# Nine key-stacking copies per pass issued from ScalarE's queue instead of SyncE's

### What does this kernel compute?

```python
x = x + 0.5 * _L0_ffn_ref(_layernorm(x), ...)
x = x + _L0_attn_ref(_layernorm(x), W, b)
x = x + 0.5 * _L0_ffn_ref(_layernorm(x), ...)
x = x + 0.5 * _L1_ffn_ref(_layernorm(x), ...)     # the layer of the change
x = x + _L1_attn_ref(_layernorm(x), Wq, Wk, Wv, P)
x = x + 0.5 * _L1_ffn_ref(_layernorm(x), ...)     # and again

def _L1_ffn_ref(x, ...):
    x = x + _attention(_rmsnorm(x, g1), wq, wk, wv, wo)   # q and k rotated (rope), causal softmax
    x = x + _moe(_rmsnorm(x, g2), gate, w1, w2, w3)       # top 2 of 4 experts
    return x
```

### What was edited?

In `pre`, the three key copies of each of the three parts leave SyncE's program and go into ScalarE's, behind the activations that write the first and the second part, and, for the third part, which VectorE writes, into the third step, behind a wait for it. The query copies and the zeros stay on SyncE, now without the key copies between them. Buffers, sizes and semaphores are the same.

```diff
                 for a, ready in enumerate((part0_ready, part1_ready, part2_ready)):
-                    sp.wait_ge(ready[s].sem, ready[s].at(n, 1))
-                    for c in range(PART):
-                        r = (c * PART + a) * HD
-                        sp.dma_start(Ks[s][r:r + HD, :, :], k_part[s][:, a, :]).then_inc(stacked[s].sem, 16)
                     sp.wait_ge(ready[s].sem, ready[s].at(n, 2))
                     for c in range(PART):
                         r = (a * PART + c) * HD
...
+            def stack_keys(n, s, a, ready):
+
+                act.wait_ge(ready[s].sem, ready[s].at(n, 1))
+                for c in range(PART):
+                    r = (c * PART + a) * HD
+                    act.dma_start(Ks[s][r:r + HD, :, :], k_part[s][:, a, :]).then_inc(stacked[s].sem, 16)
+
             def pre(n, f, s):
                 yield from front(f, s)
...
                 A(q_part[s][:, 0, :], rope_a[s][:, :], ACT.Copy).then_inc(part0_ready[s].sem, 1)
+                stack_keys(n, s, 0, part0_ready)
                 yield
...
                 A(q_part[s][:, 1, :], q_rest[s][:, :], ACT.Copy).then_inc(part1_ready[s].sem, 1)
-                yield
+                stack_keys(n, s, 1, part1_ready)
+                yield
+                stack_keys(n, s, 2, part2_ready)
                 yield
```

### Where does the old version spend its time?

One profiled execution on the slowest core, in us unless ns is written; L12 is line 12 of the kernel. 1 busy time (PEld: TensorE's weight loads), 2 busy tenths in 40 slices (PEclk: granted clock), 3 DMA queues, 4 the chain that ended last, 5 costly groups with the idle time before them and its releaser, 6 DMA issues. The chain is left out here.

```text
span 4537.6 us, 75420 instructions
## 1 busy us (share of the span) xinstructions
PE 3587.3 (79%) x22382; PEld 2152.3 (47%) x22692; DVE 2613.5 (58%) x7153; ACT 1728.2 (38%) x3123; POOL 1292.0 (28%) x2628
## 2 busy tenths in 40 slices
PE   5677788787887877878778788787887878878787
PEld 3444455444554444534445445553454535545354
DVE  5564566646566465655656546666466564665644
ACT  1334244343343433434334344243443434433433
POOL 0123222232223322223222232232322323222333
PEclk9899999999999999989999999998999999999999
DMA  1101101101001011020110201101001010010100
GB/s 49 17 15 17 17 6 15 20 12 17 12 10 27 5 17 20 2 31 2 17 20 2 30 1 17 20 9 24 5 14 20 13 19 10 8 17 14 15 14 6
DMA packets 79813, 68.95 MB, mean 15 GB/s; under 512 B 7497, under 2 KB 79057, under 8 KB 79377
## 3 DMA queue, kind: packets, MB, share of 16 engines
q1 hardware_dynamic: 77456, 62.17, 9.2%
q10 hardware_dynamic: 1920, 1.57, 0.1%
HBM read 9.20 MB, written 4.19 MB: 3 GB/s over the span
## 5 line engine op out<-in xcount | busy, mean ns | idle before, releaser
L1273 DVE TENSOR_REDUCE nmax<-bank 128x1 f32<-128x512 f32 (+3 forms) x1408 | 851.3, 637 | 646.5 <-PE bank L709 623.4
L895 ACT ACTIVATE work<-bank 128x512 f32<-128x512 f32 x1280 | 735.6, 597 | 688.2 <-PE bank L744 553.3
L1004 POOL TENSOR_SCALAR_AFFINE_SELECT work<-work 128x256 f32<-128x256 f32 (+1 forms) x1280 | 461.9, 364 | 1270.5 <-ACT work L895 1257.5
L968 POOL TENSOR_TENSOR work<-work 128x512 f32<-128x512 f32 x384 | 496.7, 1294 | 998.2 <-DVE work L1207 682.8
L709 PE MATMUL bank<-causalb,identb 128*128 128x128 bf16 x2048 | 407.9, 226 | 318.8 <-DMA Qs<-q_part 294.6
L1207 DVE SCALAR_TENSOR_TENSOR work<-work,bank 128x512 f32<-128x512 f32 x384 | 263.6, 686 | 592.2 <-PE bank L668 531.7
L707 PE MATMUL bank<-Ks,Qs 128*128 128x384 bf16 (+3 forms) x1961 | 525.3, 313 | 96.3 <-DVE nmax L1273 51.4
L744 PE MATMUL bank<-Qs,Ks 128*128 128x256 bf16 (+3 forms) x1929 | 438.3, 304 | 103.4 <-DVE nmax L1273 91.3
L679 PEld LDWEIGHTS bank<-w,work 128*128 128x128 f32 x3072 | 418.9, 201 | 168.9 <-issue 163.4
L662 PE MATMUL bank<-xT,w 128*128 128x512 f32 x768 | 438.9, 655 | 58.4 <-ACT work L857 57.1
L707 PEld LDWEIGHTS bank<-Ks,Qs 128*128 128x128 bf16 x2048 | 206.5, 101 | 586.2 <-DMA Qs<-q_part 236.3
(11 more groups left out here) (158 smaller groups left out, 4466.7 us busy)
## 6 DMA issues: line engine op xcount, KB each, us to landing
Qs<-q_part SPq DMA_DIRECT2D x288, 128.0 KB
Ks<-k_part SPq DMA_DIRECT2D x288, 32.0 KB
Xin<-in_x SPq DMA_DIRECT2D x16, 256.0 KB, 10.5
out_x<-X SPq DMA_DIRECT2D x16, 256.0 KB, 3.1
w<-in_w SPq DMA_DIRECT2D x3, 768.0 KB
Qs<-nmaxT ACTq DMA_DIRECT2D x128, 12.0 KB
Qs<-zeros SPq DMA_DIRECT2D x32, 48.0 KB
W<-in_W SPq DMA_DIRECT2D x2, 512.0 KB
```

The costliest lines, as they stand in the source:

```text
L895: A(E[s][:, m % RING, :], bank[:, ring_bank(("t", (g, u)), s), :], ACT.Exp, scale=float(HD) ** -0.5).then_inc(e_ready[s].sem, 1)
L968: G.tensor_tensor(gT[s][:, u % GR, :], upT[s][:, u % 2, :], h1T[s][:, u % 2, :], ALU.mult)\
L1004: G.affine_select(out=v, in_=v, compare_op=ALU.is_ge, fill=0.0, base=0, pattern=pat, channel_multiplier=-1).then_inc(e_masked[s].sem, 1)
L1273: V_.tensor_reduce(nmax[s][:, g % 2, heads[0]:heads[0] + c, t], src, AX_X, ALU.max, negate=True).then_inc(mx_used[s].sem, 1)
```

### What were the times without the change?

| | |
|---|---|
| time, median of 3 | 4548.45 us (4542.25 to 4548.59) |
| the profiled execution: time, span | 4539.3 us, 4537.6 us |
| TensorE matmul busy | 3587.3 us (79%) |
| VectorE busy | 2613.5 us (58%) |
| ScalarE busy | 1728.2 us (38%) |
| GpSimd busy | 1292.0 us (28%) |
| mean granted TensorE clock | 0.933 |

### Faster or slower?

The kernel now needs 3.5% more time.

The changed kernel takes 4705.79 us (median of 4, 4696.22 to 4708.65) against 4545.35 us for the kernel before on the same chip: 1.035 times as long, 95% interval 1.0331 to 1.037. The profiled execution has a span of 4706.9 us, 169.3 us over that of before, and a mean granted TensorE clock of 0.915 against 0.933. Lines move with the diff: L850 and L853 are the expert layer's pair of activations (L854, L857 before), L658 is the matmul that waits for the pair (L662 before), L863 the key copies, L705 the first matmul of the heads that the profile puts behind the landings (L709 before).

What follows compares the result with a forecast made beforehand. The bound was the other stream's expert-layer latency chain waiting for ScalarE, then TensorE's wait for the last stacking copy. 82 us beside expert layers plus 8 us beside heads made 4548 + 90 = 4638 us, range 4570 to 4700 us.

Steps and rivals of the forecast that it cites:

- a loss of 90 us: Whole kernel: 82 us from passes beside an expert layer plus 8 us from passes beside heads, added to 4548 us.
- the passes beside heads: 8 passes beside the other stream's heads: ScalarE delay partly absorbed, query copies gain more; 1 us each, 8 us.
- the price of a block beside an expert layer: First and second parts: three issues ahead of the expert layer's activation move the whole chain back by 2.2 us each.
- the stretches between the passes: Between passes: the prediction has no term; its sum counts only the 32 passes.
- The direction: Whole kernel: slower by over 0.2%, chance 0.87; the other side, ending near 4500 us, faster by over 0.2%, chance 0.08.
- the chain: Other stream's expert layer: its matmuls wait for ScalarE; TensorE waits 1.22 us for the activation pair, so delays move it.
- A block of three issues: ScalarE's queue: one copy takes 0.73 us, so three issued in order take 2.2 us.
- the forecast of 82 us for these passes: 24 passes beside an expert layer: each loses 2 x 2.2 - 1 = 3.4 us, 82 us in all.
- The gain at the landing: Third part: query copies start 0.53 us sooner and land sooner; 0.5 to 1.5 us per pass, 1 us in the middle.
- the third block costs little: Third part: its three key-copy issues on ScalarE fall into TensorE's long stop and cost little; no size given.

### Why was the prediction right in its direction and too small?

The main cause: the key copies take ScalarE's instruction stream just where the other stream's activations are due, so TensorE stops longer for these activations, and behind many of the longer stops it runs at its lower clock. Two kernels show it from both sides. Three activations of zeros put where the first and the second block of copies are issued, with all copies left on SyncE, took 4689.94 us against 4543.39 us, so 146.6 us are lost without any copy being moved, about nine tenths of the changed kernel's 160.4 us. The nine copies left in ScalarE's queue, but those of the first two parts issued singly behind activations already handed out, took 4539.57 us, the time of the kernel before. So the queue by itself does not cost the 160 us; where its issues stand does. A third kernel, the changed one with TensorE's stops beside the expert layers filled with matmuls of zeros, took 4652.32 us: with the clock kept up there, 53.5 us come back.

A pass is one run of the preparation `pre`, 32 in all. Each of its three parts has a block of three key copies, and beside it run the other stream's expert layer or heads. The prediction added up a loss of 90 us. The steps of it that failed are the passes beside heads, put at 8 us, which lost 44.4 us; the price of a block beside an expert layer, put at its own length with nothing for the clock; and the stretches between the passes, put at nothing, which lost 25.0 us. Point by point:

- The direction was right, and so was the chain: an expert layer of the other stream waits for ScalarE, and a delay of the activations moves TensorE, VectorE and GpSimd with it. TensorE's stops for the activation pair rose from 57.1 to 140.9 us.
- The 8 passes beside the heads were put at 8 us in all, because the heads were said to absorb part of the delay. They lost 44.4 us; this is the largest single miss. The heads wait for ScalarE too: it writes and copies the maxima (`nmaxT`) that their scores need. In the first and second parts of these passes TensorE's stops for that activation rose from 0.7 to 15.0 us and those for the copies of the maxima from 2.0 to 33.1 us, and the mean granted clock fell from 0.93 to 0.71. In the kernel with the activations of zeros and no copy moved these passes lost 33.5 us, so most of it is the same cause. The copy of the maxima behind the first block landed 8.8 to 9.4 us after its issue, against 2.2 to 4.9 us in the kernel before and 7.1 to 7.9 us in the kernel with the activations of zeros. That the difference between the changed kernel and that one comes from this copy standing behind three key copies in one queue is likely, but no run shows it alone.
- A block of three issues was put at 2.2 us, as three times 0.73 us. The three do take 2.19 us, but the first starts while the activation ahead of it runs (4565.42 and 4565.41 us), so the next activation comes only 1.77 us later than before (2.31 us after the one ahead of it, against 0.54 us). This term was too large.
- That such a block costs no more than its own length failed beside expert layers. TensorE's stop grew from 1.2 to 3.0 us. Behind 20 of the 46 such stops the granted clock stayed at 1.00, and the part of the pass lost 1.77 us on average; behind the other 26 it averaged 0.66 to 0.70 over the next 5 us, and the part lost 3.45 us. With eight matmuls of zeros put into each of these stops the clock was 1.00 behind all 46, and no part lost more than 2.1 us; together they lost 83.7 us and not 125.2 us. The mean granted clock of 0.933 was known, but the prediction has no term for a clock that changes.
- These two misses have opposite signs. The blocks beside expert layers were put at 2 x 2.2 us in each of 24 passes, 105.6 us; 46 blocks of 1.77 us are 81 us, and the lower clock added 26 x 1.68 = 44 us, together the 125.2 us that were lost. So the forecast of 82 us for these passes, gain included, against 99.1 us measured, is nearer than its working. One of the 24 passes, the first, has no expert layer beside it, as the other stream has not begun; it lost 0.9 us.
- The gain at the landing was put at 1 us a pass. The third part of a pass did shrink, by 26.0 us over the 23 passes beside an expert layer, about that much, but not for the reason given, so the agreement is luck: with only the third part's key copies on ScalarE the kernel took 4549.06 us, 1.0011 times the kernel before (0.9998 to 1.0024), and 0.13 us a pass were won. In the kernel with the activations of zeros the same part shrank by 14.3 us though no copy was moved. So part of it at least is delay that the long stop takes back, and not a faster landing. The query copies do start 0.5 us sooner after VectorE's instruction, and in the pass that was read closely the first score matmul came 0.44 us sooner after it.
- That the third block costs little because it falls into TensorE's long stop was right; the 4549.06 us with that block alone moved show it.
- Another 25.0 us lie between the passes, where the prediction had nothing. Seven stretches of 2.3 to 4.7 us make up 22.7 us of them, and in each of the seven the mean granted clock was lower than before (0.92 to 0.94 against 0.94 to 0.97). What lowers it there stays open.

The sum then: 99.1 + 0.9 + 44.4 + 25.0 = 169.4 us in the profiled executions, where 90 us were forecast.

Two places in the Trainium skill bear on this. Its page "DMA: Bandwidth & Descriptors", section "Issuing engines are not separate DMA queues", says that copies started by different engines run on the same 16 DMA engines, and that starting them from several engines at once saves only the time of issuing. The run with only the third part's copies moved fits: another engine issued them, and a pass became 0.13 us shorter. Its page "Advanced Engine Details and Errata", section "Sequencer and Instruction Queues", says that the sequencer pushes engine instructions into a queue and that further ones can be read and queued meanwhile. The trace with the single issues agrees: a copy issue that stands behind two activations in the program starts before either of them (4393.46 us, against 4393.85 and 4394.33 us).

### What carries over to other kernels?

Moving copy issues from an idle engine to one that computes costs what they delay in that engine's program, not its busy share: ScalarE was busy for 38% of the span, and two blocks of three issues in a pass still cost 160 us. If an engine in a latency chain must issue, put single issues behind work that is already handed to it, and never a block ahead of the next activation. When a delay lengthens a TensorE stop, read the granted clock and the matmul times behind the stop as well: here the lower clock added almost as much to 26 parts of passes as the delay itself (1.68 and 1.77 us).

### What did the runs show of the hardware?

- An issue on ScalarE's queue runs beside its activations. Single ones, 0.70 and 0.75 us in the rows read, behind queued activations cost the kernel no time (0.9996 times); a block of three, 2.19 us long, delayed the next activation by 1.77 us.
- Of 46 TensorE stops that had grown from 1.2 to about 3.0 us, 26 were followed by a granted clock of 0.66 to 0.70 on average over 5 us, and cost 1.68 us more than the 20 behind which it stayed at 1.00. The lengths of the two groups overlap, so what decides between them stays open. Behind the 46 stops of 1.2 us in the kernel before, and behind the 46 filled ones, it was 1.00 each time.
